# Attention stage of a graph network: one of four message tiles moved from VectorE to ScalarE

## The chip, the cores and the metric

The kernel runs on one core of one Trainium2 chip. The metric is the time of one launch on the device, in microseconds; the median of three runs before the change is 19597.45 us (19597.16 to 19603.88). Everything below concerns one stage of the kernel, the edge attention, which takes about a seventeenth of that time.

## What is computed

Four layers are added one after another onto a table x of 6250 rows of 256 numbers: a graph attention layer, an LSTM over the 6250 rows, a second graph layer, and a mixture of experts. The part that matters is the graph attention over 100,000 edges (sorted by node beforehand):

```python
h = (x @ W).reshape(N, H, F)                  # 4 heads of 64
al = jnp.sum(a_l * h, axis=-1)
ar = jnp.sum(a_r * h, axis=-1)
e = leaky_relu(al[row] + ar[col], 0.2)
m = segment_max(e, row)
ex = jnp.exp(e - m[row])
denom = segment_sum(ex, row)
alpha = ex / denom[row]
msg = alpha[:, :, None] * h[col]
out = segment_sum(msg, row)
```

## The kernel before, in words

The edges lie in 832 tiles of 128 edges; four tiles make a group (G = 4), so there are 208 groups (NG). All tiles of one group are handled in four tiles' worth of buffers. The stage that the change touches ("stage 4" here) runs from line 550 to line 710. For each group i, five engines do this:

- GpSimd, `gather` (lines 444 to 451): four indirect DMAs (L449), one for each tile, fetch the 260 numbers of the source node of each edge (256 of h, then 4 scores) into `rows`, which has four slots (DEEP = 4). Before the gathers of group i it waits until the messages of group i - 4 are made, counted by `s4_msg`. The loop is written out in full, not a hardware loop.
- VectorE, `mark` (L645): four one-hot tiles `hot` (edge by node of the block), made three groups ahead (AHEAD = 3).
- TensorE, `turn_hot` (L609): four transposes of `hot`, three groups ahead; ScalarE's `flip` (L583) copies the bank into `hotT`.
- TensorE, `look` (L618): four small matmuls of `hotT` with `ALM`, the per-node score and maximum, two groups ahead.
- VectorE, `score` (L659, L661, L663, L665): four short operations on 128 by 16 numbers, one group ahead; ScalarE's `weigh` (L587) takes exp and writes the four weights of each edge into columns 256 to 259 of `msg` (two buffers).
- VectorE, L678: four multiplications of 128 by 256, one for each tile: `rows` times the weights, broadcast over the 64 columns of each head, into `msg`. These are "the messages".
- TensorE, L632: for each tile j one matmul of `hot` with `msg` (128 by 260, float32) into bank `bS[j]`. It waits for message j, and for VectorE to have read the bank of group i - 1.
- VectorE, `take` (L652): adds each bank into the accumulator `B` at the block of that tile. The block comes out of a register, and each take waits for the one before.

The order on each engine is written by hand, in `body`:

- VectorE: load the block registers of group i - 1, four messages of i, four takes of i - 1, score of i + 1, marks of i + 3.
- TensorE: four sums of i (L632), look of i + 2, transposes of i + 3.
- ScalarE: exp of i + 1 (L587), then the copy `flip` of i + 3 (L583).

All engines but GpSimd run the middle of this in a hardware loop whose body holds four groups.

Of the kernel before, what the change touches and what calls it, by code (L numbers as in the profile page):

```python
# [22 lines left out]
ACT = mybir.ActivationFunctionType  # L23
# [4 lines left out]
D = 256  # L28
# [7 lines left out]
NHEAD, FH = 4, 64  # L36
G = 4
# [37 lines left out]
def build(nc, x, src, dst, ew, W, a_l, a_r, W_ih, W_hh, b_ih, b_hh, W_lin, b_lin, fw, bw,  # L75
          Wg, bg, gamma, beta, Wr, br, W1, b1, W2, b2, out):
    top = ExitStack()
    with top:
        def sb(name, shape, dt=F32, ctx=top):
            return ctx.enter_context(nc.sbuf_tensor(name, shape, dt))  # L80

        def sem(name):
            return top.enter_context(nc.semaphore(name))

        v, s, g, m = nc.vector, nc.scalar, nc.gpsimd, nc.tensor.matmul
# [4 lines left out]
        gat_d = nc.dram_tensor("gat_table", (NB * P, MW), F32, kind="Internal").ap()  # L90
# [45 lines left out]
        with st:  # L136
# [42 lines left out]
            with nc.Block() as block:  # L179
                @block.sync  # L180
                def _(e):
                    full = (NB - 1) * P
                    e.wait_ge(s1_set, 1)
                    e.dma_start(src_i[0:P - 1, :], src[0:(P - 1) * EC].rearrange("(p j) -> p j", j=EC)).then_inc(s1_ld[0], 16)
                    e.dma_start(src_i[P - 1:P, 0:ELAST], src[(P - 1) * EC:E].rearrange("(p j) -> p j", p=1)).then_inc(s1_ld[0], 16)
                    for f, o, a in ((1, dst_i, dst), (2, ew_f, ew)):
                        e.dma_start(o[0:P - 1, :], a[0:(P - 1) * EC].rearrange("(p j) -> p j", j=EC)).then_inc(s1_ld[f], 16)
                        e.dma_start(o[P - 1:P, 0:ELAST], a[(P - 1) * EC:E].rearrange("(p j) -> p j", p=1)).then_inc(s1_ld[f], 16)
                    e.dma_start(X[:, 0:NB - 1, :], x[0:full, :].rearrange("(b p) d -> p b d", p=P)).then_inc(s1_x, 16)
                    e.dma_start(X[0:LAST, NB - 1, :], x[full:N, :]).then_inc(s1_x, 16)  # L190
                    e.wait_ge(s1_pad, 2)
                    e.dma_start(sorted_d.rearrange("(p t) f -> p (t f)", p=P), pad_rec[:, :, :].rearrange("p t f -> p (t f)")).then_inc(s1_padded, 16)

                    e.wait_ge(s1_x, 32)
                    e.wait_ge(s1_padded, 16)
# [223 lines left out]
        DEEP, AHEAD = 4, 3  # L419
# [20 lines left out]
        def lo(i, j):  # L440
            return SE[:, bass.ds(i * G + j, 1), 0].bitcast(F32)

        def gather(e, slot, table, free, got, each=1):

            for i in range(NG):
                if i >= DEEP:
                    e.wait_ge(free, (i - DEEP + 1) * each)
                for j in range(G):
                    g.indirect_dma_start(out=slot[i % DEEP][:, j, :], out_offset=None, in_=table,  # L449
                                         in_offset=bass.IndirectOffsetOnAxis(ap=SE[:, i * G + j, 1:2], axis=0)).then_inc(got[i % DEEP], 16)  # L450

        def arrived(e, got, i, q):

            e.wait_ge(got[q], 16 * G * (i // DEEP + 1) if isinstance(i, int) else (i - q) * (16 * G // DEEP) + 16 * G)

        def early(i, n):
            return isinstance(i, int) and i < n

        def over(i, n):
            return isinstance(i, int) and i >= NG - n  # L460
# [91 lines left out]
        with st:  # L552
            rows = [sb(f"rows{q}", [P, G, MW], ctx=st) for q in range(DEEP)]
            msg = [sb(f"msg{q}", [P, G, MW], ctx=st) for q in range(2)]
# [4 lines left out]
            s4_got = [sem(f"s4_got{q}") for q in range(DEEP)]  # L559
# [4 lines left out]
            s4_z = [sem(f"s4_z{k}") for k in range(4)]  # L564
            s4_exp = sem("s4_exp")
            s4_msg = sem("s4_msg")
            s4_sum = sem("s4_sum")
            s4_acc = sem("s4_acc")
            s4_end = sem("s4_end")
# [2 lines left out]
            with nc.Block() as block:  # L572
                @block.gpsimd
                def _(e):
                    gather(e, rows, gat_d, s4_msg, s4_got, G)

                @block.scalar
                def _(e):
                    def flip(i, q):
                        e.wait_ge(s4_T, i + 1)  # L580
                        if not early(i, 2):
                            e.wait_ge(s4_look, i - 1)
                        s.activation(hotT[q % 2][:, :, :].rearrange("p g e -> p (g e)"), bT[q % 2][:, :], ACT.Copy).then_inc(s4_hotT, 1)  # L583

                    def weigh(i, q):
                        e.wait_ge(s4_z[3], i + 1)
                        s.activation(msg[q % 2][:, :, D:MW], z[q % 2][:, :, :], ACT.Exp).then_inc(s4_exp, 1)  # L587

                    def body(i, q, first, last):
                        if first:  # L590
                            for n in range(AHEAD):
                                flip(n, n)
                            weigh(i, q)
                        if not last:
                            weigh(i + 1, (q + 1) % DEEP)
                        if not over(i, AHEAD):
                            flip(i + AHEAD, (q + AHEAD) % DEEP)
                    groups(e, body)

                @block.tensor  # L600
                def _(e):
                    regs = registers(e, "look_block")

                    def turn_hot(i, q):
                        e.wait_ge(s4_hot, i * G + G)
                        if not early(i, 2):
                            e.wait_ge(s4_hotT, i - 1)
                        for j in range(G):
                            ins = nc.tensor.transpose(bT[q % 2][:, j * P:(j + 1) * P], hot[q][:, j, :], ident[:, :])  # L609
                        ins.then_inc(s4_T, 1)  # L610

                    def look(i, q):
                        blocks = blocks_of(e, regs, i)
                        e.wait_ge(s4_hotT, i + 1)
                        if not early(i, 2):
                            e.wait_ge(s4_z[2], i - 1)
                        for j in range(G):
                            ins = m(bL[q % 2][:, j * 8:(j + 1) * 8], hotT[q % 2][:, j, :], blk(ALM, blocks[j]), start=True, stop=True)  # L618
                        ins.then_inc(s4_look, 1)

                    def body(i, q, first, last):
                        if first:
                            turn_hot(0, 0)
                            turn_hot(1, 1)
                            look(0, 0)
                            look(1, 1)
                            turn_hot(2, 2)
                        for j in range(G):
                            e.wait_ge(s4_msg, i * G + j + 1)
                            if not first:  # L630
                                e.wait_ge(s4_acc, (i - 1) * G + j + 1)
                            m(bS[j][:, 0:MW], hot[q][:, j, :], msg[q % 2][:, j, :], start=True, stop=True).then_inc(s4_sum, 1)  # L632
                        if not over(i, 2):
                            look(i + 2, (q + 2) % DEEP)
                        if not over(i, AHEAD):
                            turn_hot(i + AHEAD, (q + AHEAD) % DEEP)
                    groups(e, body)

                @block.vector
                def _(e):  # L640
# [30 lines left out]
                    def body(i, q, first, last):  # L671
                        p = q % 2
                        if not first:
                            blocks = blocks_of(e, regs, i - 1)
                        e.wait_ge(s4_exp, i + 1)
                        hr, hm = (t[:, :, 0:D].rearrange("p g (h f) -> p g h f", h=NHEAD) for t in (rows[q], msg[p]))
                        for j in range(G):
                            v.tensor_tensor(hm[:, j, :, :], hr[:, j, :, :],  # L678
                                            msg[p][:, j, D:MW].rearrange("p (h o) -> p h o", o=1).to_broadcast([P, NHEAD, FH]), ALU.mult).then_inc(s4_msg, 1)
                        if not first:  # L680
                            for j in range(G):
                                take(i - 1, j, early(i, 2), blocks)
                        if not last:
                            score(i + 1, (q + 1) % DEEP)
                        if not over(i, AHEAD):
                            mark(i + AHEAD, (q + AHEAD) % DEEP)
                        if last:
                            blocks = blocks_of(e, regs, i)
                            for j in range(G):
                                take(i, j, False, blocks)  # L690
# [977 lines left out]
```

## Time and profile before

| what | value |
|---|---|
| median of the three timed runs | 19597.45 us |
| the profiled execution, time | 19602.56 us |
| the profiled execution, span from first to last instruction | 19600.8 us |
| VectorE busy over the whole span | 10995.0 us (56%) |
| ScalarE busy | 7137.1 us (36%) |
| TensorE matmul busy | 13407.6 us (68%) |
| GpSimd busy | 3251.1 us (17%) |

The shares are averages over stages with different limits. Most of the span, from about 3.8 ms to 16.5 ms, is the LSTM, which the change doesn't touch. Stage 4 lies in the third fortieth to the fourth fortieth of the page's slices, from 2.50 ms to 3.67 ms. Times are counted from the start of the span. A row of the timeline shows the start, the time taken, the engine, the line, the operation, how many instructions are merged in the row, and in brackets the idle time of that engine before it with what ended it. PEld is the loading of TensorE's weights, PE its matmuls.

### The profile page before, as it was taken

The numbers are of one execution on the slowest core, as the hardware profiler recorded it, in microseconds if no ns is written. First come the engines' busy times: TensorE is split into PE (matmuls) and PEld (weight loads), VectorE is DVE, ScalarE is ACT, GpSimd is POOL, SyncE is SP. The second block draws the span as 40 slices with busy tenths as digits, with TensorE's granted clock in tenths as the row PEclk, the third lists the DMA queues.
The fourth block names the chain that finished last, engine by engine and source line by source line (L and its number), as shares of the span: only waits on it lengthen the run. The fifth ranks groups of instructions, "written<-read, shape, count | busy, mean of one in ns | idle before, by whom it ended". The sixth has DMA issues, their size and how long they took to land. (4 is left out here: it accounts for less than half of the span.)

```text
span 19600.8 us, 643818 instructions
## 1 busy us (share of the span) xinstructions
PE 13407.6 (68%) x241581; PEld 10018.2 (51%) x241582; DVE 10995.0 (56%) x66810; ACT 7137.1 (36%) x36969; POOL 3251.1 (17%) x3541
## 2 busy tenths in 40 slices
PE   0209978577777777777777777777777764556999
PEld 0103355366666666666666666666666642342434
DVE  7308878655555555555555555555555565443222
ACT  0009911144444444444444444444444431001111
POOL 1777766300000000000000000000000003750000
PEclk9999988655555555555555555555555556777999
DMA  0000033200000000000000000000000001330000
GB/s 21 15 5 2 2 88 96 48 3 3 3 3 3 3 3 3 3 3 3 3 3 3 3 3 3 3 3 3 3 3 3 3 2 56 105 85 11 3 4 4
DMA packets 177046, 303.88 MB, mean 16 GB/s; under 512 B 87956, under 2 KB 118000, under 8 KB 173682
## 3 DMA queue, kind: packets, MB, share of 16 engines
q0 software_dynamic: 131664, 225.03, 4.7%
q8 instruction: 1865, 30.56, 0.7%
q1 hardware_dynamic: 42530, 40.21, 0.6%
q14 instruction: 987, 8.09, 0.1%
HBM read 242.27 MB, written 22.75 MB: 14 GB/s over the span
## 5 line engine op out<-in xcount | busy, mean ns | idle before, releaser
L881 PE MATMUL bank<-h_parts,w_lo 128*128 128x1 f16 x100000 | 4523.6, 166 | 1683.7 <-DVE h_parts L997 1683.7
L985 DVE TENSOR_REDUCE gate_in<-bank 128x2 f32<-128x10 f32 x25000 | 3402.4, 167 | 2700.4 <-PE bank L887 2700.4
L881 PEld LDWEIGHTS bank<-h_parts,w_lo 128*128 128x128 f16 x100000 | 3631.9, 105 | 2236.6 <-DVE h_parts L997 2204.8
L887 PE MATMUL bank<-h_parts,w_hi 128*128 128x2 f16 x100000 | 4204.2, 166 | 0.0
L887 PEld LDWEIGHTS bank<-h_parts,w_hi 128*128 128x128 f16 x100000 | 3633.3, 104 | 0.0
L813 ACT ACTIVATE sig_f<-gate_in 128x2 f32<-128x2 f32 x6250 | 1270.4, 203 | 6089.6 <-DVE gate_in L985 6089.6
L895 PE MATMUL bank<-xp,ident_b 128*128 128x6 bf16 x25000 | 1736.9, 179 | 1661.9 <-DVE gate_in L985 1470.3
L895 PEld LDWEIGHTS bank<-xp,ident_b 128*128 128x128 bf16 x25000 | 1239.1, 109 | 2348.3 <-DVE gate_in L985 2141.9
L861 POOL COPY B<-h_rows 128x256 f32 (+1 forms) x49 | 19.4, 396 | 12099.8 <-DVE h_rows L998 12099.8
L997 DVE TENSOR_TENSOR h_parts<-sig_o,tan_c 128x2 f16<-128x2 f32 x6250 | 1030.6, 165 | 1688.3 <-ACT tan_c L821 1688.3
L819 ACT ACTIVATE sig_o<-gate_in 128x2 f32<-128x2 f32 x6250 | 1269.2, 203 | 579.2 <-DVE gate_in L985 3.9
L505 PE MATMUL bank<-diag,ones 128*128 128x512 f32 x1664 | 872.9, 606 | 681.1 <-ACT diag L491 679.8
L821 ACT ACTIVATE tan_c<-scan_out 128x2 f32<-128x2 f32 x6250 | 1271.9, 204 | 9.7 <-DVE scan_out L994 9.7
L815 ACT ACTIVATE scan_add<-gate_in 128x2 f32<-128x2 f32 x6250 | 1259.0, 201 | 0.0
L817 ACT ACTIVATE scan_by<-gate_in 128x2 f32<-128x2 f32 x6250 | 1243.9, 199 | 0.0
L491 ACT ACTIVATE diag<-ident,ar_e 128x128 f32<-128x128 f32 x3328 | 992.8, 387 | 636.7 <-DMA ar_e<-ar_table,SE 631.5
L990 DVE TENSOR_TENSOR scan_add<-sig_f,scan_out 128x2 f32<-128x2 f32 x6250 | 1007.9, 161 | 347.0
L1000 DVE TENSOR_TENSOR h_parts<-h_rows,h_parts 128x2 f16<-128x2 f32 x6250 | 1030.4, 165 | 216.0
L994 DVE TENSOR_TENSOR_SCAN scan_out<-scan_by,scan_add 128x4 f32<-128x4 f32 x6250 | 1044.0, 167 | 11.4 <-ACT scan_by L817 11.4
L1604 DVE TENSOR_TENSOR hT<-hT,bank 128x512 f32<-128x512 f32 (+1 forms) x416 | 272.9, 657 | 1293.0 <-ACT hT L1490 1292.9
L998 DVE TENSOR_TENSOR h_rows<-sig_o,tan_c 128x2 f32<-128x2 f32 x6250 | 964.2, 154 | 0.0
L1272 PE MATMUL bank<-fe,hot 128*128 128x256 f32 x1664 | 609.8, 531 | 499.6 <-DMA fe<-feat_table,SE 335.0
(267 smaller groups left out, 16330.4 us busy)
## 6 DMA issues: line engine op xcount, KB each, us to landing
ar_e<-ar_table,SE POOLq DMA_INDIRECT x832, 2.3
rows<-gat_table,SE POOLq DMA_INDIRECT x832
fe<-feat_table,SE POOLq DMA_INDIRECT x832, 2.7
sorted_edges<-B POOLq DMA_INDIRECT x782, 2.1
gat_table<-hrow SPq DMA_DIRECT2D x49, 130.0 KB, 1.9
feat_table<-B SPq DMA_DIRECT2D x1, 6272.0 KB, 19.7
X<-in_x SPq DMA_DIRECT2D x1, 6144.0 KB
out<-X SPq DMA_DIRECT2D x12, 512.0 KB
```

The costliest lines, as they stand in the source:

```text
L813: s.activation(sig_f[:, :], gate_in[:, 0, :], ACT.Sigmoid, scale=1 / W_SCALE).then_inc(f_ready, 1)
L815: s.activation(scan_add[:, :, 0], gate_in[:, 1, :], ACT.Tanh, scale=1 / W_SCALE)
L817: s.activation(scan_by[:, :, 1], gate_in[:, 2, :], ACT.Sigmoid, scale=1 / W_SCALE).then_inc(scan_ready, 1)
L819: s.activation(sig_o[:, :], gate_in[:, 3, :], ACT.Sigmoid, scale=1 / W_SCALE)
L821: s.activation(tan_c[:, :], scan_out[:, :, 1], ACT.Tanh).then_inc(tanh_cell, 1)
L881: m(bG[n][:, h * SUMS:h * SUMS + 1], w_lo[:, k, n * KD + h, :], h_parts[:, k, 0:1], start=False, stop=False, skip_group_check=True)
L887: ins = m(bG[n][:, h * SUMS:h * SUMS + 2], w_hi[:, k, n * KD + h, :], h_parts[:, k, :], start=False, stop=k == KD - 1, skip_group_check=True)
L895: m(bG[n][:, 0:KD * SUMS].rearrange("p (h c) -> p c h", c=SUMS)[:, 2:SUMS, :], ident_b[:, :], xp[r][:, :, u, n * KD:(n + 1) * KD], start=T ...
L985: v.tensor_reduce(gate_in[:, n, :], bG[n][:, 0:KD * SUMS].rearrange("p (h c) -> p h c", c=SUMS), AX.X, ALU.add).then_inc(summed[n], 1)
L994: v.tensor_tensor_scan(flat(scan_out), flat(scan_by), flat(scan_add), 0.0, ALU.mult, ALU.add).then_inc(cell, 1)
L997: v.tensor_tensor(h_parts[:, :, 0], sig_o[:, :], tan_c[:, :], ALU.mult).then_inc(h_first, 1)
L1000: v.tensor_tensor(h_parts[:, :, 1], hcol, h_parts[:, :, 0], ALU.subtract).then_inc(h_second, 1)
```

## The change

In each group the message of the fourth tile (j = 3) is made by ScalarE in place of VectorE. VectorE's loop at L678 runs over three tiles. ScalarE gets, at the head of its `body` for group i, a wait for its own exp, a wait for the gathered rows, and four activations (one for each head, 128 by 64, function Copy, with the edge's weight as the per-partition scale), the last of which raises a new semaphore `s4_last`. `s4_msg` now rises by three a group. The waits follow: TensorE's fourth sum waits for `s4_last`; GpSimd waits for both semaphores before it gathers into a slot again.

```diff
-        def gather(e, slot, table, free, got, each=1):
+        def gather(e, slot, table, free, got, each=1, last=None):

             for i in range(NG):
                 if i >= DEEP:
                     e.wait_ge(free, (i - DEEP + 1) * each)
+                    if last is not None:
+                        e.wait_ge(last, i - DEEP + 1)
                 for j in range(G):
                     g.indirect_dma_start(out=slot[i % DEEP][:, j, :], out_offset=None, in_=table,
...
+            s4_last = sem("s4_last")
...
-                    gather(e, rows, gat_d, s4_msg, s4_got, G)
+                    gather(e, rows, gat_d, s4_msg, s4_got, G - 1, s4_last)
...
                             for n in range(AHEAD):
                                 flip(n, n)
                             weigh(i, q)
+                        e.wait_ge(s4_exp, i + 1)
+                        arrived(e, s4_got, i, q)
+                        for h in range(NHEAD):
+                            ins = s.activation(msg[q % 2][:, G - 1, h * FH:(h + 1) * FH], rows[q][:, G - 1, h * FH:(h + 1) * FH], ACT.Copy,
+                                               scale=msg[q % 2][:, G - 1, D + h:D + h + 1])
+                        ins.then_inc(s4_last, 1)
                         if not last:
                             weigh(i + 1, (q + 1) % DEEP)
                         if not over(i, AHEAD):
...
                         for j in range(G):
-                            e.wait_ge(s4_msg, i * G + j + 1)
+                            if j < G - 1:
+                                e.wait_ge(s4_msg, i * (G - 1) + j + 1)
+                            else:
+                                e.wait_ge(s4_last, i + 1)
                             if not first:
                                 e.wait_ge(s4_acc, (i - 1) * G + j + 1)
...
-                        for j in range(G):
+                        for j in range(G - 1):
                             v.tensor_tensor(hm[:, j, :, :], hr[:, j, :, :],
                                             msg[p][:, j, D:MW].rearrange("p (h o) -> p h o", o=1).to_broadcast([P, NHEAD, FH]), ALU.mult).then_inc(s4_msg, 1)
```

## Rows read from the trace of the kernel before

**Rows 1.** Busy time by stretch: the middle of stage 4.
```profile
core 0: us, PE busy (x) PEld busy (x) DVE busy (x) ACT busy (x) POOL busy (x), PEclk, DMA share, GB/s
...
2700.00:3600.00 900.00, 731.59 (x3224) 513.45 (x3224) 730.23 (x2578) 130.86 (x322) 609.87 (x646) 0.85 0.36 95
```

**Rows 2.** Groups of instructions by line, 2700 to 3600 us: busy, mean, idle before.
```profile
L449 POOL DMA_INDIRECT rows<-gat_table,SE x646 | 611.0, 946 | 290.9 <-issue 148.9 <-DVE msg L678 142.0
L632 PE MATMUL bank<-msg,hot 128*128 128x260 f32 x1292 | 490.9, 513 | 149.2 <-DVE B L652 148.8
...
L652 DVE TENSOR_TENSOR B<-B,bank 128x260 f32 x646 | 273.6, 423 | 102.8 <-DVE B L652 54.4 <-PE bank L632 48.4
```

**Rows 3.** Timeline of VectorE: one group whole, then the starts of later ones.
```profile
3044.03 1.43 DVE L678 TENSOR_TENSOR msg<-rows,msg 128x256 f32<-128x256 f32 x4 [0.63 <-issue]
3045.38 0.42 DVE L652 TENSOR_TENSOR B<-B,bank 128x260 f32 x1
3046.01 0.43 DVE L652 TENSOR_TENSOR B<-B,bank 128x260 f32 x1 [0.22 <-DVE B L652]
...
3047.63 0.17 DVE L659 TENSOR_TENSOR z<-bank,rows 128x16 f32<-128x16 f32 x1
...
3048.41 0.88 DVE L645 TENSOR_SCALAR hot<-iota_row,SE 128x128 f32<-128x128 f32 x4
3049.51 1.43 DVE L678 TENSOR_TENSOR msg<-rows,msg 128x256 f32<-128x256 f32 x4 [0.23 <-issue]
...
3066.37 1.43 DVE L678 TENSOR_TENSOR msg<-rows,msg 128x256 f32<-128x256 f32 x4 [0.63 <-issue]
```

**Rows 4.** Who waited for whom, 2499 to 3667 us: total, times, longest.
```profile
DVE z L659 <- DMA rows<-gat_table,SE: 7.7, 6, 4.7
DVE msg L678 <- ACT msg L587: 2.3, 3, 1.6
```

**Rows 5.** Timeline of GpSimd in mid-stage: the first gather of a group.
```profile
3051.22 0.94 POOL L449 DMA_INDIRECT rows<-gat_table,SE  x1 [0.79 <-DVE msg L678]
```

**Rows 6.** Timeline of GpSimd and VectorE in the stage's first 170 us.
```profile
2518.19 1.42 DVE L678 TENSOR_TENSOR msg<-rows,msg 128x256 f32<-128x256 f32 x4
...
2518.87 1.56 POOL L449 DMA_INDIRECT rows<-gat_table,SE  x1 [0.31 <-issue]
...
2522.34 0.17 DVE L659 TENSOR_TENSOR z<-bank,rows 128x16 f32<-128x16 f32 x1 [0.48 <-DMA rows<-gat_table,SE]
...
2524.49 1.58 POOL L449 DMA_INDIRECT rows<-gat_table,SE  x1 [0.30 <-issue]
...
2664.36 1.16 POOL L449 DMA_INDIRECT rows<-gat_table,SE  x1 [0.30 <-issue]
```

**Rows 7.** ScalarE by line, whole span: busy us, mean ns of one, idle before.
```profile
L491 ACT ACTIVATE diag<-ident,ar_e 128x128 f32<-128x128 f32 x3328 | 992.8, 387 | 636.7 <-DMA ar_e<-ar_table,SE 631.5 <-PE bank L506 1.9
L829 ACT ACTIVATE xp<-bank 128x128 bf16<-128x128 f32 x1176 | 855.2, 727 | 19.5 <-PE bank L926 7.9 <-PE bank L930 7.7 <-issue 3.9
...
L583 ACT ACTIVATE hotT<-bank 128x512 f32<-128x512 f32 x208 | 124.2, 597 | 427.2 <-PE bank L609 427.2
L587 ACT ACTIVATE msg<-z 128x16 f32<-128x16 f32 x208 | 44.9, 216 | 588.2 <-DVE z L665 588.2
```

**Rows 8.** Timeline of ScalarE: sixteen scaled copies in a row in stage 3.
```profile
1999.63 4.78 ACT L491 ACTIVATE diag<-ident,ar_e 128x128 f32<-128x128 f32 x16
```

**Rows 9.** Timeline of ScalarE and TensorE in stage 4, two places.
```profile
2545.38 0.21 ACT L587 ACTIVATE msg<-z 128x16 f32<-128x16 f32 x1 [1.13 <-DVE z L665]
```
```profile
3056.43 0.60 ACT L583 ACTIVATE hotT<-bank 128x512 f32<-128x512 f32 x1 [2.26 <-PE bank L609]
3059.43 0.21 ACT L587 ACTIVATE msg<-z 128x16 f32<-128x16 f32 x1 [2.41 <-DVE z L665]
3061.33 0.60 ACT L583 ACTIVATE hotT<-bank 128x512 f32<-128x512 f32 x1 [1.68 <-PE bank L609]
```
```profile
3056.91 2.59 PE L632 MATMUL bank<-msg,hot 128*128 128x260 f32 x8 [0.52 <-DVE B L652]
```

## The prediction

> **What bounds the stage now.** The question is read in four views, in this order. First, the stretches: in the middle of stage 4 no engine is full. In 900 us VectorE is busy 730, TensorE 732, GpSimd 610 and ScalarE only 131 [rows 1]; ScalarE's 322 instructions are 161 groups of two, so a group takes 900 / 161 = 5.59 us. The engine that sets this has to be found in the gaps, not in the shares.
>
> Second, VectorE's timeline. Four messages start at 3044.03, the next groups' at 3049.51, and four groups later at 3066.37 [rows 3]: 22.34 us for four groups, 5.585 us each, of which three are 5.48 long and the one at the turn of the loop, whose gap is 0.63 and not 0.23, is 5.9. Inside a group nothing is waited for from another engine: four messages, a take every 0.63 us (0.42 to 0.43 of work and 0.21 to 0.22 until the take before has landed), the short operations from 3047.63, the marks from 3048.41 and 0.23 for loading the block registers [rows 3]. The idle time ahead of the takes in those 900 us is 102.8 us over 646 [rows 2], 0.16 each; part of it is put down to TensorE, but the gap is 0.21 in either case, the take's own chain. Third, the list of waits: over the whole stage VectorE waited 7.7 us for gathered rows and 2.3 us for the exp [rows 4]. So VectorE's own sequence of instructions is the bound: work plus its own latencies.
>
> Fourth, who is next. GpSimd needs 0.95 us for a gather and a gap of 0.30 before it [rows 5, 6]; its floor is 4 x 1.25 = 5.0 us a group. In mid-stage the gap ahead of a group's first gather is 0.79, released by VectorE's messages [rows 5], so GpSimd waits for VectorE there. TensorE waits for VectorE's takes 148.8 us in 161 groups [rows 2], 0.92 a group, so it needs 5.59 - 0.92 = 4.67 on average at a granted clock of 0.85 [rows 1]. ScalarE needs 0.22 + 0.60 = 0.81 us of 5.59 [rows 7].
>
> **The change part by part.**
>
> *Removed from VectorE: one message a group.* Four messages start and are followed by the take within 1.35 us (3044.03 to 3045.38) [rows 3], so one is worth 0.3375 us, though four end only after 1.43: they overlap in their last 0.08. This lies on the path. 208 x 0.3375 = 70.2 us. What could hide the gain is the preparation of the first take (a register operation and two waits on the sequencer), which runs while messages execute. After a take with nothing ahead of it, it costs at most the 0.21 us of a gap; three messages still cover 1.0 us. I count nothing for it; without any cover it would be 0.21 a group, 44 us.
>
> *Added to ScalarE: four activations a group, 128 by 64 with a scale from SBUF.* No row has this form. The lower bound is the exp of 16 columns, 0.216, the upper the scaled copy of 128 columns, 0.387 alone [rows 7] and (4.78 - 0.387) / 15 = 0.293 in a row [rows 8]. Four take between 0.86 (4 x 0.216, no overlap assumed) and 3 x 0.293 + 0.387 = 1.27 us; I take 1.1, nearer the scaled copy [rows 7, 8], which has the same kinds of operands. ScalarE's load becomes 0.81 + 1.1 = 1.9 us of 5.2; it is far from a bound, and only its place in the chains counts. By the Trainium skill ("ScalarE: Activation LUTs", What ACT_TABLE_LOAD costs) four would be 1.05 us: 0.186 + 0.093 for the pointer + 64 x 0.00083 each, an overlap of 0.093 between them. The same formula gives 0.386 for the copy of 128 columns, and the trace agrees.
>
> *What is queued behind them on ScalarE.* The four follow the `flip` of i + 2 and stand ahead of the exp of i + 1. The room is the idle time between those two, 2.41 us in an ordinary group; of the 208 waits (588.2 us [rows 7], a mean of 2.8) the shortest is 1.13 [rows 9], and only five are under 1.2. So the exp is late by at most some 0.1 us, in a handful of groups. Behind the exp VectorE has 0.88 of marks and 0.23 of register load to do [rows 3] before it wants the result, and the exp takes 0.22, so even that is covered. If the cover were gone, VectorE would wait for the exp.
>
> *Moved wait: the fourth sum waits for ScalarE.* Take the tightest form of the row: the flip starts at 3056.43 and ends at 3057.03; the eight passes of L632 start at 3056.91 and take 2.59, so the fourth tile's start 1.94 later, at 3058.85 [rows 9]. Room 1.82 us. VectorE's first take comes 0.34 earlier after the change, which leaves 1.48, and 1.1 (at most 1.27) is needed. I cost it at nothing. What is queued behind this wait on TensorE is the look of i + 2 and the transposes of i + 3, and through those the next flip; this ring is the loss rival below.
>
> *Moved wait: GpSimd waits for both semaphores.* The slot comes free about 1 us later within the group (flip end + 1.1, against the end of VectorE's messages). The gathers of a group take 5.0 us and are wanted by VectorE's score almost three groups later, so a slack of some 6 us swallows this. 204 more waits on GpSimd's sequencer: no row shows one alone; between 0 and 0.30 each (the whole gap between gathers, with everything in it [rows 6]), and near 0, as the first gather of a group that finds its wait satisfied has the same gap as the others. Even 0.05 would give 5.05, under 5.245.
>
> *GpSimd's floor is soft.* The first groups show what happens while the gathers are behind: the fourth gather of a group begins at 2518.87, 0.68 us into the messages that start at 2518.19, and takes 1.56 in place of 0.95; the next 1.58, 5.62 us later, and VectorE waits 0.48 for rows [rows 6]. 33 gathers, the last at 2664.36, took 0.97 to 1.58 [rows 6]; later hardly any is long, since GpSimd then starts in step with the messages. The stretched ones end about 0.82 us after the end of a message; a shorter train of messages (1.09 in place of 1.43) should cut 1.56 to about 1.23, which makes 3 x 1.25 + 0.30 + 1.23 = 5.28 us a group where gathers and messages lock. The Trainium skill ("GPSIMD Engine Reference", Key points) has GpSimd share its SBUF interfaces with VectorE, with contention from VectorE's instructions with two SBUF inputs; the messages are such, the takes (one input in PSUM) are not. By that rule this change takes a quarter of the contention away, and the trace agrees as far as only gathers beside messages are long.
>
> *The sum.* VectorE's period becomes 5.585 - 0.3375 = 5.245 us, and GpSimd at 5.0 to 5.28 is next, only just behind. Of the 70.2 us I take off 1.7 for the first five groups, which gathers bound, and 4 for groups in which the lock at 5.28 binds (5.28 against 5.245, 0.035 in half of the groups, 104 x 0.035 = 3.6). That is -64.5 us. On the profiled execution (19602.56) it gives 19538; that run was 5.1 over the median of 19597.45, which is the base for the forecast: 19533 us, -0.33%.
>
> **The rivals.**
>
> *GpSimd becomes the bound in earnest.* For: VectorE was 0.58 us slower than GpSimd's floor and will be only 0.245 slower; the release comes later and at another phase, so gathers may fall on messages again. Against: fewer messages, and slack of a group. If the lock stays as bad as in the first groups, 5.62 us a group [rows 6], the gain is gone: 208 x 0.035 = +7 us, 19605. If the stretch is smaller but every group pays an extra wait of 0.05, 5.33 us: 208 x 0.255 = -53, 19544.
>
> *The ring of TensorE and ScalarE becomes the bound; this is the side of a loss.* Transposes, flip, four activations, fourth sum, look, transposes. From the fourth sum's start (3058.85) to the next flip's start (3061.33) is 2.48 us, the flip 0.60 [rows 9], so the ring is 3.1 + 4t with t the price of an activation. It reaches VectorE's new 5.245 at t = 0.53 and the old 5.585 at t = 0.62. At 0.387, without any overlap, it is 4.65. It decides only if t is like the 0.597 of the 512-column copy, or beyond it like the 0.727 of L829 [rows 7], where the ring is 6.0: 208 x 0.42 = +88 us, 19685. Against: those rows read PSUM with 2 to 8 times the columns or another output type. The Trainium skill ("ScalarE: Activation LUTs", Rules for kernel authors) gives multiplications to VectorE and not to ScalarE; its point is the price of one instruction, and here 4 activations (1.1 us) do indeed replace one of 0.34, but on an engine with 4.8 us free in each group.
>
> *The change does not shorten VectorE's sequence.* The message goes but a gap of the same size opens, if the take's preparation is what lasts 1.35 us. Against: takes follow each other with that preparation in 0.21. It would give 19597, or -26 us with the 0.21 above: 19571.
>
> **How the numbers follow.** VectorE stays the bound, with 5.245 to 5.30 us a group: 0.62, 19533 (19522 to 19545). GpSimd at about 5.33 to 5.38: 0.15, 19544 to 19555. GpSimd locked or VectorE's gap, near no change: 0.14, 19571 to 19605. The ring or something else that delays VectorE by waits on ScalarE: 0.09, around 19685. What a measurement of this kernel can tell from no change is about 0.2%, 39 us, so faster begins below 19558: 0.62 + 0.15 = 0.77, less 0.02 for cases at the edge, is 0.75; within, 0.14 and one of these is 0.15; slower, 0.09 and the other is 0.10. The range of 8 in 10 goes from 19518 (all 70 us, and a few more from fewer stretched gathers) to 19580.
>
> **What the profile after would show.** Messages x3 a group, 1.09 us, and the first take 1.01 after their start; starts of the messages 20.99 us apart over four groups. ScalarE's activations near 0.33 us, four in 1.0 to 1.2, the exp still released by VectorE's L665. No wait of TensorE for ScalarE of any size at the fourth sum. GpSimd's wait before a group's first gather put down to ScalarE, and shrunk from 0.79 to under 0.6. It would be wrong if VectorE's L659 waited for the gathers in most groups (GpSimd is the bound), if L632 waited for ScalarE (the ring), or if a gap opened between the third message and the first take.

## The result, and the profile after

The changed kernel takes 19526.38 us (median of 7 runs, 19524.82 to 19531.25) where the kernel before takes 19597.45: 71.1 us less, a ratio of 0.9964 (95% interval 0.9952 to 0.9976). The forecast was 19533 us, -0.33%; measured is -0.36%. Stage 4, in which the whole change lies, is the sixth to the eighth of the forty slices of the page before (2.50 to 3.67 ms).

The busy times by stretch and the groups by line of the middle of stage 4, of the changed kernel (columns as in [rows 1, 2]; L451 is the gather, L644 the sum, L664 the take, L690 VectorE's message and L600 ScalarE's):

```profile
2700.00:3560.00 860.00, 735.77 (x3269) 499.95 (x3269) 693.36 (x2455) 287.10 (x979) 641.55 (x657) 0.87 0.38 102
```
```profile
L451 POOL DMA_INDIRECT rows<-gat_table,SE x657 | 642.0, 977 | 218.5 <-issue 200.3 <-ACT msg L600 17.0 <-DVE msg L690 1.2
L644 PE MATMUL bank<-msg,hot 128*128 128x260 f32 x1311 | 486.5, 504 | 106.7 <-DVE B L664 105.8
L664 DVE TENSOR_TENSOR B<-B,bank 128x260 f32 x655 | 277.8, 424 | 104.3 <-DVE B L664 56.1 <-PE bank L644 48.2
...
L690 DVE TENSOR_TENSOR msg<-rows,msg 128x256 f32<-128x256 f32 x489 | 179.5, 423 | 45.8 <-issue 41.0
L600 ACT ACTIVATE msg<-rows,msg 128x64 f32<-128x64 f32 x652 | 171.3, 336 | 0.0
```

860 us hold 163 groups (652 of ScalarE's activations, four a group), 5.28 us each against 5.59 [rows 1]. ScalarE's busy time rose from 131 in 900 us to 287 in 860, and no line of another engine shows an idle time put down to its messages but GpSimd's, 17 us. One activation takes 0.336 us. One group in time (all engines, same layout as [rows 3, 9]):

```profile
3040.09 1.09 DVE L690 TENSOR_TENSOR msg<-rows,msg 128x256 f32<-128x256 f32 x3 [0.21 <-issue]
...
3041.10 0.42 DVE L664 TENSOR_TENSOR B<-B,bank 128x260 f32 x1
3041.41 0.60 ACT L586 ACTIVATE hotT<-bank 128x512 f32<-128x512 f32 x1 [2.16 <-PE bank L618]
...
3041.57 2.62 PE L644 MATMUL bank<-msg,hot 128*128 128x260 f32 x8 [0.20 <-DVE B L664]
...
3041.90 1.05 ACT L600 ACTIVATE msg<-rows,msg 128x64 f32<-128x64 f32 x4
...
3044.17 0.22 ACT L590 ACTIVATE msg<-z 128x16 f32<-128x16 f32 x1 [1.22 <-DVE z L677]
```

The first take starts 1.01 us after the messages (1.35 before [rows 3]) and no gap has opened between them. ScalarE's four activations end at 3042.95; the eight passes of the sums end at 3044.19, so the last two, the fourth sum, begin about 3043.5 and don't wait for ScalarE. The exp comes 1.22 us later and is still released by VectorE's score. At the loop's turn, four groups lie between these two rows, 20.97 us, where it was 22.34 [rows 3]:

```profile
3056.04 1.10 DVE L690 TENSOR_TENSOR msg<-rows,msg 128x256 f32<-128x256 f32 x3 [0.62 <-issue]
...
3077.01 1.10 DVE L690 TENSOR_TENSOR msg<-rows,msg 128x256 f32<-128x256 f32 x3 [0.64 <-issue]
```

How much of the 71 us lies in the stage is read from the first and last start of the takes, and the LSTM from those of its matmul; first the two rows of the kernel before, then those of the changed one (count, least, median and greatest duration in ns, first and last start):

```profile
L652 DVE TENSOR_TENSOR B<-B,bank x832: 409/426/427, 2513.9 to 3667.3; 128x260 f32 x167
...
L881 PE MATMUL bank<-h_parts,w_lo x100000: 165/165/188, 3848.7 to 16037.2; 128*128 128x1 f16 x200
```
```profile
L664 DVE TENSOR_TENSOR B<-B,bank x832: 409/426/427, 2514.1 to 3605.2; 128x260 f32 x167
...
L893 PE MATMUL bank<-h_parts,w_lo x100000: 164/166/188, 3786.6 to 15970.5; 128*128 128x1 f16 x200
```

Stage 4 went from 1153.4 to 1091.1 us, 62.3 less. The LSTM, which is the same program, took 12188.5 and 12183.9, and what follows it 3563.6 and 3555.3. I don't count those 13 us to the change: in two of the experiments below the same two stretches read 12182.3 and 3567.0, and 12180.1 and 3558.4, so they move by as much from program to program. So the stage's own account is used in all that follows ("stage", first to last take of the one profiled execution), beside the median.

### The profile page after: what moved, and what is told of

It is laid out like the page before. It is cut to its first block and busy times, and to the rows that moved or that the text cites. A ratio compares the mean times of both kernels' runs of the same rounds, so it can differ in the third digit from the quotient of the medians.

```text
span 19525.8 us, 644804 instructions
## 1 busy us (share of the span) xinstructions
PE 13402.8 (69%) x241581; PEld 10004.8 (51%) x241582; DVE 10918.7 (56%) x66602; ACT 7326.4 (38%) x37801; POOL 3271.6 (17%) x3541
```

## The experiments

| kernel | median us | against the kernel before | stage us | stage against 1153.4 |
|---|---|---|---|---|
| changed kernel | 19526.4 | -71.1 | 1091.1 | -62.3 |
| fourth message left out | 19532.0 | -64.5 | 1085.3 | -68.1 |
| both engines make it | 19599.0 | +2.5 | 1154.1 | +0.7 |
| two messages on ScalarE | 19508.9 | -87.6 | 1069.6 | -83.8 |
| two messages left out | 19494.5 | -102.0 | 1058.1 | -95.3 |
| eight activations | 19527.2 | -71.0 | 1090.5 | -62.9 |
| twelve activations | 19842.7 | +244.5 | 1407.1 | +253.7 |
| marks between takes, three messages | 19498.9 | -99.2 | 1061.9 | -91.5 |
| marks between takes, four messages | 19515.2 | -82.9 | 1070.0 | -83.4 |
| no messages | 19473.4 | -120.5 | 1047.0 | -106.4 |
| marks between takes, three gathers | 19434.0 | -159.9 | 1000.5 | -152.9 |

The third column goes by runs of the kernel before taken beside each kernel: their medians are 19597.5 us for the changed kernel, 19596.5 for the next four, 19598.1 for the four from eight activations on, and 19593.9 for no messages and three gathers. The last column and the difference of the medians differ by -14 to +4 us; that lies in other stages, or in how far the profiled execution is from the median.

The theory tested: VectorE's own sequence sets the time of a group; the change shortens it by one message, ScalarE's work lies beside it, and GpSimd's gathers are next. The rivals: the added work or the added waits cost something; the ring of TensorE and ScalarE binds; the gain is from another order of things.

**The fourth message made by nobody.** Of the changed kernel:

```diff
-                        e.wait_ge(s4_exp, i + 1)
-                        arrived(e, s4_got, i, q)
-                        for h in range(NHEAD):
-                            ins = s.activation(msg[q % 2][:, G - 1, h * FH:(h + 1) * FH], rows[q][:, G - 1, h * FH:(h + 1) * FH], ACT.Copy,
-                                               scale=msg[q % 2][:, G - 1, D + h:D + h + 1])
-                        ins.then_inc(s4_last, 1)
...
-                            if j < G - 1:
-                                e.wait_ge(s4_msg, i * (G - 1) + j + 1)
-                            else:
-                                e.wait_ge(s4_last, i + 1)
+                            e.wait_ge(s4_msg, i * (G - 1) + min(j, G - 1 - 1) + 1)
```

> The changed kernel without ScalarE's part: VectorE makes three messages of four, nobody makes the fourth (its 256 columns stay zero, so that part of the computation is missing), and no engine waits for ScalarE's message. Theory (the gain is VectorE's 0.34 us a group, and ScalarE's work and the new waits cost nothing): the same time as the changed kernel, 19526 us, within 10. Rival (ScalarE's four activations or the new waits cost something on the path): faster than 19526 by what they cost; by 20 us or more if that is 0.1 us a group.

Measured: 19532.0 us (19530.5 to 19534.3), ratio 0.9967 (0.9955 to 0.9979). Within the 10 us. The takes of this kernel:

```profile
L655 DVE TENSOR_TENSOR B<-B,bank x832: 408/426/427, 2513.9 to 3599.2; 128x260 f32 x167
```

The stage is 1085.3 us, 5.243 a group over 207 steps; by the same measure the kernel before has 5.572, and less 0.3375 that would be 5.235. So the removal is worth 68 of its 70 us, and ScalarE's part, the waits and what they do to GpSimd cost 5.8 us in the stage, 0.03 a group. By the medians this kernel is 5.6 us slower than the changed one and not faster, so a cost of this size is seen in the stage alone.

**Both engines make it.** Of the changed kernel:

```diff
+            spare = [sb(f"spare{q}", [P, D], ctx=st) for q in range(2)]
...
-                            ins = s.activation(msg[q % 2][:, G - 1, h * FH:(h + 1) * FH], rows[q][:, G - 1, h * FH:(h + 1) * FH], ACT.Copy,
+                            ins = s.activation(spare[q % 2][:, h * FH:(h + 1) * FH], rows[q][:, G - 1, h * FH:(h + 1) * FH], ACT.Copy,
...
-                        for j in range(G - 1):
+                        for j in range(G):
                             v.tensor_tensor(hm[:, j, :, :], hr[:, j, :, :],
```

> VectorE makes all four messages as in the kernel before, and ScalarE makes its four activations as well, into a spare tile nobody reads; GpSimd waits for both. Theory: the time of the kernel before, 19597 us, within 10, as ScalarE's work is beside the path. Rival (the new place of the exp behind four activations, or GpSimd's later release, costs): slower than 19597 by 20 us or more. If the gain of the change came from another order of things and not from VectorE's 0.34 us, this kernel would be faster than 19597.

Measured: 19599.0 us (19595.4 to 19602.4), ratio 1.0001 (0.9992 to 1.0010), stage 1154.1:

```profile
L662 DVE TENSOR_TENSOR B<-B,bank x832: 408/426/427, 2514.2 to 3668.3; 128x260 f32 x167
```

Four activations on ScalarE cost nothing beside VectorE's four messages. With the run before this, the gain is that of VectorE's missing instruction: taken out alone it brings 68.1 us of stage, and all the rest of the change without it brings none.

**Two messages on ScalarE, and two left out.** The first moves the third tile too (waits and counts follow); the second makes neither on any engine.

```diff
-                        for h in range(NHEAD):
-                            ins = s.activation(msg[q % 2][:, G - 1, h * FH:(h + 1) * FH], rows[q][:, G - 1, h * FH:(h + 1) * FH], ACT.Copy,
-                                               scale=msg[q % 2][:, G - 1, D + h:D + h + 1])
-                        ins.then_inc(s4_last, 1)
+                        for j in range(G - 2, G):
+                            for h in range(NHEAD):
+                                ins = s.activation(msg[q % 2][:, j, h * FH:(h + 1) * FH], rows[q][:, j, h * FH:(h + 1) * FH], ACT.Copy,
+                                                   scale=msg[q % 2][:, j, D + h:D + h + 1])
+                            ins.then_inc(s4_last, 1)
...
-                        for j in range(G - 1):
+                        for j in range(G - 2):
                             v.tensor_tensor(hm[:, j, :, :], hr[:, j, :, :],
```

> ScalarE makes the messages of the third and the fourth tile, VectorE two. VectorE's own sequence would take 5.585 - 0.675 = 4.91 us a group. Theory (GpSimd is next, 5.0 to 5.1 us a group with its stretched gathers): 5.05 to 5.1, that is 208 x 0.5 = 104 us under the kernel before, about 19493 us, some 30 under the changed kernel, and VectorE waits for gathered rows. Rival (the ring of transposes, copy, eight activations of 2.0 us, fourth sum and look is next, 2.48 + 0.5 + 2.0 = 5.0, and more where TensorE's clock is low): TensorE waits for ScalarE, 5.2 or more, no gain over 19526. Rival (nothing is next): 4.91, 19457 us.

> VectorE makes two messages and nobody makes the other two (their 256 columns stay zero, so that part of the computation is missing); ScalarE has nothing added. This shows what GpSimd allows without the ring. Theory (GpSimd is the next bound): 5.0 to 5.1 us a group, 19490 us, within 10 of the kernel with two messages on ScalarE. If the ring binds there, this one is faster than that by 20 us or more.

Measured: 19508.9 us (19504.3 to 19513.8), ratio 0.9955 (0.9942 to 0.9969), and 19494.5 us (19493.5 to 19497.4), ratio 0.9948 (0.9934 to 0.9961). The second message brings 17 us where the first brought 71, and without any messages on ScalarE it would be 32. Neither number was met (19493, or no gain over 19526), as both theories have a part: the kernel with two left out has GpSimd as its bound (VectorE waits for rows 38 times, GpSimd's gaps are all about 0.30), and with ScalarE's eight activations the ring adds 11.5 us of stage. The waits of that kernel with two on ScalarE, and its timeline:

```profile
PE bank L645 <- ACT msg L601: 214.1, 396, 0.9
...
DVE msg L691 <- ACT msg L590: 102.5, 195, 1.8
```
```profile
3040.22 0.60 ACT L586 ACTIVATE hotT<-bank 128x512 f32<-128x512 f32 x1 [2.50 <-PE bank L619]
...
3040.71 2.00 ACT L601 ACTIVATE msg<-rows,msg 128x64 f32<-128x64 f32 x8
...
3042.62 0.20 ACT L590 ACTIVATE msg<-z 128x16 f32<-128x16 f32 x1
...
3042.85 0.70 PE L645 MATMUL bank<-msg,hot 128*128 128x260 f32 x2 [0.25 <-ACT msg L601]
...
3043.74 1.05 PE L628 MATMUL bank<-ALM,hotT 128*128 x8 [0.19 <-issue]
...
3044.65 0.63 PE L619 MATMUL bank<-ident,hot 128*128 128x128 f32 x4
...
3045.32 0.60 ACT L586 ACTIVATE hotT<-bank 128x512 f32<-128x512 f32 x1 [2.50 <-PE bank L619]
```

From copy to copy it is 5.10 us: 0.49 to the first activation, 2.14 to the fourth sum, 2.47 to the next copy. That is the ring of the expectation (2.48 + 0.5 + 2.0), closed. The exp now has no idle time before it, as it is queued behind the eight, and VectorE waits for it.

**How much ScalarE can take.** Ahead of its four activations ScalarE runs them once more into a spare tile, or twice (then `range(2)`):

```diff
+                        for k in range(1):
+                            for h in range(NHEAD):
+                                s.activation(spare[:, k, h * FH:(h + 1) * FH], rows[q][:, G - 1, h * FH:(h + 1) * FH], ACT.Copy,
+                                             scale=msg[q % 2][:, G - 1, D + h:D + h + 1])
```

> The changed kernel, but ahead of its four activations ScalarE runs the same four once more into a spare tile: eight, about 2.0 us, and the fourth sum waits for the last. The ring of TensorE and ScalarE (2.48 us from the fourth sum to the next copy, 0.5 of copy, eight activations) becomes 5.0 to 5.1 us, still under VectorE's 5.245. Theory: the time of the changed kernel, 19526, up to 10 us more. Rival (what is added to ScalarE shows at once on the path): 208 x 0.96 = 200 us more, 19726.

> The changed kernel with twelve activations on ScalarE (eight into a spare tile), about 2.9 us. Theory (the ring decides from 5.245 us on): the ring is 2.48 + 0.5 + 2.9 + some 0.1 = 6.0 us a group, against 5.57 before: 208 x 0.45 = 90 us slower than the kernel before, about 19690 (19660 to 19710), and TensorE waits for ScalarE. Rival (ScalarE has slack as long as its own load of 3.7 us is under 5.2): still 19526.

Measured: 19527.2 us (19524.1 to 19528.2), ratio 0.9963 (0.9949 to 0.9977); and 19842.7 us (19841.1 to 19845.3), ratio 1.0125 (1.0109 to 1.0140). A whole microsecond more on ScalarE in each group costs nothing, though the fourth sum then waits for ScalarE 110 times (60.1 us in all); the next one costs 1.5. So there is a point from which the ring decides, as the theory has it and between the two as it says, but the price is 245 us and not 90, far outside the expected 19660 to 19710. The timeline of the kernel with twelve (L602 spare, L605 message, L649 sum, L632 look, L623 transposes), the end of one group and the whole next one:

```profile
3037.69 0.70 PE L649 MATMUL bank<-msg,hot 128*128 128x260 f32 x2 [1.01 <-ACT msg L605]
...
3040.17 0.60 ACT L587 ACTIVATE hotT<-bank 128x512 f32<-128x512 f32 x1 [2.50 <-PE bank L623]
...
3042.57 1.05 ACT L605 ACTIVATE msg<-rows,msg 128x64 f32<-128x64 f32 x4
...
3043.75 0.95 PE L649 MATMUL bank<-msg,hot 128*128 128x260 f32 x2 [2.30 <-ACT msg L605]
...
3044.68 1.87 PE L632 MATMUL bank<-ALM,hotT 128*128 x8
...
3046.40 1.09 PE L623 MATMUL bank<-ident,hot 128*128 128x128 f32 x4
...
3047.53 0.60 ACT L587 ACTIVATE hotT<-bank 128x512 f32<-128x512 f32 x1 [3.81 <-PE bank L623]
```

From the fourth sum to the next copy it is 2.48 us in the first of the two (3037.69 to 3040.17), as in the working, but 3.78 in the second: there the look takes 1.87 and the transposes 1.09, where the kernel with two messages on ScalarE has 1.05 and 0.63. In the second TensorE works at the lower of its two clock levels: the granted clock is 0.52 from 3044 to 3046 us and 0.50 from 3046 to 3049 (first row below). Of 129 groups between 2600 and 3480 us 76 take 3.7 to 3.8 and 53 take 2.5. The groups with 2.5 are about 6.1 us long, the 6.0 that was expected; the others are 7.3. The other two rows are the granted clock over the middle of the stage, of the kernel with two messages on ScalarE and of the one with twelve activations:

```profile
3046.00:3049.00 3.00, 3.00 (x11) 2.64 (x12) 2.31 (x10) 1.47 (x6) 2.39 (x3) 0.50 0.43 125
```
```profile
2700.00:3500.00 800.00, 606.90 (x3100) 407.58 (x3100) 602.06 (x2169) 403.91 (x1551) 603.76 (x623) 0.98 0.38 104
```
```profile
2700.00:3500.00 800.00, 618.02 (x2344) 457.70 (x2343) 489.21 (x1759) 417.87 (x1645) 444.43 (x469) 0.68 0.29 78
```

**Marks between the takes.** VectorE's take waits 0.21 us for the one before; a mark fits in. Once on the changed kernel, once on the kernel before:

```diff
-                        if not first:
-                            for j in range(G):
-                                take(i - 1, j, early(i, 2), blocks)
+                        for j in range(G):
+                            if not first:
+                                take(i - 1, j, early(i, 2), blocks)
+                            if not over(i, AHEAD):
+                                mark1(i + AHEAD, (q + AHEAD) % DEEP, j)
                         if not last:
                             score(i + 1, (q + 1) % DEEP)
-                        if not over(i, AHEAD):
-                            mark(i + AHEAD, (q + AHEAD) % DEEP)
```

> The changed kernel with one thing more: VectorE's four marks are put one behind each take, in the 0.21 us in which the next take waits for the one before. A take and a mark then need 0.63 us together and not 0.85; VectorE's sequence shortens by about 0.7 us a group, to 4.5. Theory (GpSimd is the next bound at 5.07 to 5.2 us a group): the time of the kernel with two messages left out, 19490 to 19505, and VectorE waits for gathered rows. Rival (VectorE's takes are bound by something that the marks lengthen): 19526 or more.

> The kernel before (all four messages on VectorE) with the marks put between the takes. VectorE's sequence: 5.57 - 0.7 = 4.9 us. Theory (GpSimd at 5.07 to 5.2 is the bound): 19490 to 19510, the same as with the change, so that the change is worth nothing once VectorE's gaps are filled. Rival (VectorE is still the bound): slower than the interleaved kernel with three messages by up to 70 us.

Measured: 19498.9 us (19497.5 to 19500.1), ratio 0.9949 (0.9935 to 0.9963); and 19515.2 us (19510.9 to 19516.7), ratio 0.9957 (0.9943 to 0.9970). The first beats both kernels, by 99 and 27 us, and is bound by GpSimd; its waits and a piece of its timeline:

```profile
POOL rows L451 <- issue: 241.2, 792, 0.3
...
DVE msg L693 <- ACT msg L590: 119.8, 206, 1.6
...
DVE z L674 <- DMA rows<-gat_table,SE: 51.4, 141, 4.6
```
```profile
3042.89 0.43 DVE L667 TENSOR_TENSOR B<-B,bank 128x260 f32 x1
3043.23 0.28 DVE L656 TENSOR_SCALAR hot<-iota_row,SE 128x128 f32<-128x128 f32 x1
...
3043.53 0.43 DVE L667 TENSOR_TENSOR B<-B,bank 128x260 f32 x1
...
3045.68 0.17 DVE L674 TENSOR_TENSOR z<-bank,rows 128x16 f32<-128x16 f32 x1 [0.89 <-DMA rows<-gat_table,SE]
```

Takes stay 0.64 us apart with a mark between them. VectorE now waits for the exp in nearly every group (the marks were what covered it) and for rows in 141, GpSimd for nobody. The second kernel shows what the change is worth once VectorE's gaps are filled: 16 us by the medians, 8 in the stage, not 71. It is not the nothing that was expected, and 19515 lies outside 19490 to 19510. With four messages VectorE waits for rows 3 times only, so GpSimd is not its bound; in every group it waits for the exp:

```profile
DVE msg L681 <- ACT msg L587: 115.2, 208, 1.6
...
DVE z L662 <- DMA rows<-gat_table,SE: 5.5, 3, 4.7
```

**Whose fault are the long gathers, and does GpSimd bind.** The kernel before with no messages at all (GpSimd then waits for `s4_z[0]`, the score's reading of the rows, and TensorE's sums wait for the exp), and the interleaved kernel with a quarter of the gathers gone (`later` is G - 1, and the count that `arrived` waits for follows):

```diff
-                        for j in range(G):
+                        for j in range(0):
                             v.tensor_tensor(hm[:, j, :, :], hr[:, j, :, :],
```
```diff
-                for j in range(G):
+                for j in range(G if i < DEEP else later):
                     g.indirect_dma_start(out=slot[i % DEEP][:, j, :], out_offset=None, in_=table,
```

> The kernel before with no messages on any engine (256 of 260 columns of each message stay zero, so that part of the computation is missing); the four weights, the sums and the takes stay, and GpSimd waits for the score's reading of the rows. VectorE's sequence is 4.2 us, so GpSimd is the bound. Theory (the gathers are stretched by VectorE's messages alone): hardly any gather over 0.97 us, 5.0 us a group, 12 us under the kernel with two messages, 19480. Rival (the stretching has another cause, and comes wherever GpSimd runs without waiting): some 80 long gathers as there, 19494.

> The interleaved kernel with three messages on VectorE, but from the fifth group on only three of the four tiles are gathered (the fourth keeps old rows, so that part of the computation is wrong on the fourth tile). Theory (GpSimd binds the interleaved kernel): faster than its 19499 us; what is next is VectorE with its wait for the exp, messages 1.01, takes and marks 2.45, score 0.62, exp 0.66 and 0.1 for the loop turn, 4.85 us, so some 50 us less, 19445 (19430 to 19465). Rival (GpSimd is not the bound there but VectorE's wait for the exp or TensorE): 19499, within 10.

Measured: 19473.4 us (19471.7 to 19477.2), ratio 0.9938 (0.9925 to 0.9952); and 19434.0 us (19431.2 to 19434.3), ratio 0.9918 (0.9905 to 0.9932). The gathers of the kernel without messages, then those of the changed kernel:

```profile
L449 POOL DMA_INDIRECT rows<-gat_table,SE x832: 942/946/1044, 2499.5 to 3539.9; - x167
```
```profile
L451 POOL DMA_INDIRECT rows<-gat_table,SE x832: 940/946/1232, 2499.9 to 3584.1; - x167
```

None is over 1.044 us without messages, and those over 0.965 together lose 1.4 us; from first to last gather it is 1040.4 us, 1.252 each, 5.01 a group. With messages the longest is 1.232. So VectorE's messages stretch GpSimd's gathers. And with a quarter of the gathers gone the interleaved kernel is 61 us faster (-159.9 against -99.2; 61.4 in the stage), so GpSimd was its bound.

## Why the prediction was right, and where a step was off

*The bound was VectorE's own sequence:* shown. Filling ScalarE (both engines) does nothing, taking one message off VectorE (left out) gives 68.1 us of stage where 70.2 was worked out. (5.585 less 0.3375 is 5.2475 and not the 5.245 of the sum; nothing else in it hangs on that.)

*The price of the message, 0.3375 by the distance of starts and not 0.419 by its duration:* right. The stage became shorter by 68.1 us over 207 steps, 0.329 each; 0.3375 makes 69.9, 0.419 would make 87. Nothing opened between the third message and the first take.

*ScalarE's four activations, 1.1 us:* 1.05 measured, 0.336 for one. The Trainium skill ("ScalarE: Activation LUTs", What ACT_TABLE_LOAD costs) led to an estimate of 1.05, and the trace agrees.

*Their cover:* right, with more room than needed. The fourth sum and the exp waited for nothing that ScalarE did, and 0.95 us more was free too. The release of the slot came later than written, 1.4 us after the old one and not about 1 (the activations end 2.86 us after the start of the messages, 3040.09 to 3042.95, where the fourth message ended after 1.43); what that costs, if anything, is within the 5.8 us above.

*The first groups:* the stretched fourth gather was to fall from 1.56 (the one at 2518.87 [rows 6]) to about 1.23, and did:

```profile
2519.03 1.23 POOL L451 DMA_INDIRECT rows<-gat_table,SE  x1 [0.30 <-issue]
```

*GpSimd afterwards:* this step failed. The prediction has it that the change takes a quarter of the contention away, and that GpSimd's wait would be put down to ScalarE and shrink to under 0.6 us. In fact the contention grew: 189 gathers of the changed kernel are over 0.965 us and lose 26.8 us together against the usual 0.946, where it was 39 and 6.8. And GpSimd hardly waits for messages any more (waits of the changed kernel, 2499 to 3610 us, with VectorE's for rows):

```profile
POOL rows L451 <- ACT msg L600: 19.2, 32, 2.1
...
DVE z L671 <- DMA rows<-gat_table,SE: 12.1, 8, 4.7
...
POOL rows L451 <- DVE msg L690: 3.7, 12, 0.3
```

44 waits of GpSimd, 23 us, where it was 142.0 us in the middle of the stage alone [rows 2].

Where the long gathers lie can be counted in the traces. In the kernel before, 33 gathers start inside a group's messages (more than 0.1 us behind their start and ahead of their end), and 31 of those are long; in the changed kernel 186 do, and 147 are long. Of the gathers that meet no message at all, none of 605 is long before and 2 of 501 after. So it is the moment of the gather that changed. Either part of the change raises the count alone: with both engines making the message (four on VectorE, GpSimd waits for ScalarE too) 183 gathers are long and lose 29.9 us, with the fourth message left out (three on VectorE, GpSimd waits for VectorE alone, in about half of the groups) 104 are, and lose 14.3. The likely reason, argued from the timelines and not tried by itself: before, the wait for VectorE's last message set the moment of the gathers of each group; where that wait is rare or another one, they drift, and some fall inside the messages.

The Trainium skill ("GPSIMD Engine Reference", Key points) says that GpSimd contends with VectorE's instructions with two SBUF inputs, and the traces agree: without messages no gather is over 1.044 us. What was taken from it, that a quarter fewer such instructions take a quarter of the loss away in this change, did not hold. Their number does count where GpSimd runs on without waiting: with the marks between the takes 21.3 us are lost with four messages and 16.8 with three. But how many gathers fall inside the messages counted for more.

With its long gathers and some longer gaps GpSimd needed 1084.1 us for its 831 steps, 5.22 a group, beside VectorE's 5.243: not the bound, but with nothing to spare. At the end VectorE does wait for rows:

```profile
3591.66 0.17 DVE L671 TENSOR_TENSOR z<-bank,rows 128x16 f32<-128x16 f32 x1 [1.71 <-DMA rows<-gat_table,SE]
3598.45 0.17 DVE L671 TENSOR_TENSOR z<-bank,rows 128x16 f32<-128x16 f32 x1 [2.27 <-DMA rows<-gat_table,SE]
```

These 4.0 us are most of the 5.8 that separate the changed kernel from the one with the message left out. The sum had taken off 5.7 us for GpSimd (1.7 + 4), so the stage was forecast at -64.5 and came to -62.3. That the size fits is luck: the 4 us stood for a lock of gathers and messages in half of the groups, and VectorE waited for rows 8 times only (12.1 us, against 6 times and 7.7 us before [rows 4]), six times at the start of the stage and twice at its end. The remaining 8.8 us of the median lie outside the stage; no run ties them to the change, and it is luck that they did not take the time further from the forecast.

*The rivals.* GpSimd as the bound in earnest: not here, but one step away; with one more message left out, or with the marks moved, it is. With one more message moved to ScalarE the ring closes first, at 5.10 us a group. The ring: its closing at 5.1 us with eight activations is as worked out; the loss rival's price was mis-sized, since 2.48 us from the fourth sum to the next copy holds only at the upper clock level (3.78 at the lower one, which is granted in 76 of 129 groups of the kernel with twelve activations). The change that does not shorten VectorE's sequence: ruled out.

## What to carry to other kernels

When no engine is full, follow the engine that waits for nobody: its instructions, its waits for its own results and its register loads are the period, and an instruction taken from it is worth the distance between starts. Ask at once who is next and by how much: here 0.34 us a group was moved, the next engine was 0.58 away, and the second such move paid a quarter to a third of the first. An engine with 4.8 us of idle in a group can take an instruction that costs three times as much there, as long as the chain through it closes in less than the period. And idle gaps between dependent instructions are room for independent ones: reordering VectorE's own work gave 83 us without any work moved.

## What was not expected of the hardware

- Gathers on GpSimd that no longer wait for VectorE's last message collide with the messages more often than gathers that do: 26.8 us lost against 6.8, with three messages in place of four.
- In the changed kernel eleven of GpSimd's gaps between gathers are 1.2 to 2.1 us and not 0.30, 14.9 us more than usual in all. Five have no releaser in the profile and lie exactly 104 gathers apart; the other six are put down to ScalarE's message, each before a group's first gather, and lie exactly 96 apart. One of the five:

```profile
3051.27 1.09 POOL L451 DMA_INDIRECT rows<-gat_table,SE  x1 [1.60 <-issue]
```

  The kernel with both engines has such gaps too (up to 2.7 us), and those with eight and twelve activations (up to 2.1 us without a releaser). The kernel before and the one with the fourth message left out have, apart from waits for messages, at most 0.55 there. The interleaved kernel has the second wait as well, but no such gap. What they are stays open.
- The granted clock of TensorE does not follow its busy share: 0.98 where it is busy 607 of 800 us, 0.85 where 732 of 900 [rows 1], 0.68 where 618 of 800. Between 2700 and 3500 us its matmuls pause at most 0.85 us at a time in the first, 1.46 in the kernel before and 2.3 in the last.
- The LSTM, which no kernel here changes, reads 12173.1 to 12188.5 us in the twelve profiles, 15 us apart, where the runs of one program differ by 3 to 10 us in their whole time; for a change of 0.3% the account of the stage itself is needed beside the median.
